# Attention with squared scores: the far quarter from a state of 153 features, score rows kept on chip

## The diff under test

Keys 0 to 511 against queries 512 to 1023 (`FAR`) are no longer scored tile by tile. For each head 153 squared features stand in: (sum over two terms)\*\*2 for 136 pairs and the 17 terms alone. GpSimd builds the key side from keys by token, TensorE sums it with the values into a state, which is turned by two transposes; ScalarE squares the query side (128 features per head, and the 25 over of four heads in one tile). What remains is cut into five quads of 512 columns for four heads. The score rows are written on chip for two groups at a time (`q_rows[k][place]`), 32 rows per head, high and low; 16-row pieces are moved by DMA from one on-chip buffer to another, and each near score is the sum of two products. The projections of values and of keys by token are made per batch, among the groups. `keep_busy` issues five, then two, 512-column products, ahead of the first score block, whose result nothing reads.

```diff
-        hi, lo = ([sb(f"{n}{k}", [P, T], F32R) for k in range(STAGES)] for n in ("hi", "lo"))
-        q_rows, k_rows = ([sb(f"{n}_rows{k}", [P, HPG // 2, T], F32R) for k in range(2)] for n in "qk")
+        q_rows, k_rows = ([[sb(f"{n}_rows{k}{place}", [P, T], F32R) for place in range(UNIT_GROUPS)] for k in range(2)] for n in "qk")
+        k_lo, k_lo_second = [sb(f"k_lo{k}", [P, T], F32R) for k in range(2)], sb("k_lo_second", [P, T], F32R)
...
+        QUADS = (((0, 0, 512),), ((1, 128, 256), (3, 384, 128), (1, 384, 128)), (), ((4, 512, 512),), ((2, 256, 256), (6, 768, 256)),
+                 ((5, 640, 256), (7, 896, 128), (5, 896, 128)))
...
         @block.sync
-            def rows(g):
...
-                        for blk in twice:
-                            sp.dma_start(stacked[gi % 2][rows_of(blk), :, :].bitcast(F32), high).then_inc(rows_in[gi % 2], LOADED)
+            def move_rows(kind, n):
...
+                if kind == "q":
+                    sp.wait_ge(high_done, high_to("q", n) + 1)
+                    for h in range(HPG):
+                        sp.dma_start(rows[0][then(h), :].bitcast(F32), q_lo[first(h), :].bitcast(F32)).then_inc(moved, LOADED)
+                        sp.dma_start(rows[1][first(h), :].bitcast(F32), q_lo[then(h), :].bitcast(F32)).then_inc(moved, LOADED)
...
         @block.tensor
+            def keep_busy(times):
+                for _ in range(times):
+                    nc.tensor.matmul(sums[:, halves[0]], wk[:, 0:P], x_T[:, halves[0]], start=True, stop=True)
...
+            def score(g, q):
+                for pair in range(HPG // 2):
+                    slot_free(pe, "quad", (g, q, pair))
...
+                to = 0
+                for tile, start, width in QUADS[q]:
+                    for term, heads in enumerate(zip(*(parts_of(g, h, tile, start, width) for h in range(HPG)))):
+                        for h, (keys, queries) in enumerate(heads):
+                            pair, bank = divmod(h, 2)
+                            mm = nc.tensor.matmul(slot_of("quad", (g, q, pair))[:, bank * BANK + to:bank * BANK + to + width], keys, queries,
+                                                  start=(term == 0), stop=(term == 1))
+                    to += width
+                mm.then_inc(scores_ready, 1)
+
+            def score_far(g):
...
+                for h in range(HPG):
+                    pair, bank = divmod(h, 2)
+                    mm = nc.tensor.matmul(slot_of("quad", (g, FAR, pair))[:, halves[bank]], sums_of_two[row_tiles[h], :],
+                                          q_rows[unit][place][row_tiles[h], halves[1]], start=True, stop=True)
...
+            def sum_states(g):
...
+                for t in range(FAR_TILES):
+                    for h in range(HPG):
+                        mm = nc.tensor.matmul(sums[row_tiles[h], BANK:BANK + FEATURES], v_strips[:, t, HPG * gi + h, :], features[:, t * HPG + h, :],
+                                              start=(t == 0), stop=(t == FAR_TILES - 1), tile_position=(0, STRIP * h))
...
+            def add_far(g):
...
+                for h in range(HPG):
+                    nc.tensor.matmul(sums[row_tiles[h], halves[1]], state[g % 2][:, 0, row_tiles[h]], of_quad(g, FAR)[:, h, :], start=True, stop=False,
+                                     tile_position=(0, STRIP * h))
+                for h in range(HPG):
+                    mm = nc.tensor.matmul(sums[row_tiles[h], halves[1]], state[g % 2][:, 1, row_tiles[h]], over[:, :], start=False, stop=False,
+                                          tile_position=(0, STRIP * h))
...
             def group(g):
+                at(g, score, 1)
+                for kind, n in next_rows(g):
+                    project_rows(kind, n)
+                at(g, add_values, 0)
+                at(g, score_far)
+                at(g - 1, add_values, 5)
+                at(g, add_values, 1)
+                at(g, score_over)
+                at(g, score, 3)
+                at(g, sum_states)
+                at(g, score, 4)
+                at(g, turn_states)
...
+                at(g, score, 5)
+                at(g, add_far)
+                at(g + 1, score, 0)
+                at(g, add_values, 3)
...
+                at(g, add_values, 4)
+
+            pe.wait_ge(w_in, LOADED)
+            project_rows("q", 0)
+            pe.wait_ge(k_in, KEYS * LOADED)
+            project_rows("k", 0)
+            project_values(0)
+            project_tokens(0)
+            keep_busy(5)
+            pe.wait_ge(c_in, CONSTANTS * LOADED)
+            sums_before(0)
+            keep_busy(2)
+            pe.wait_ge(const, 7)
+            score(0, 0)
...
         @block.gpsimd
-                for m in SHARED(g):
-                    pool.wait_ge(copied, shared_to(g, m))
-                    nc.gpsimd.tensor_tensor(probs_of(m), probs_of(m), probs_of(m), ALU.mult).then_inc(pool_squared, 1)
+            def features_of(g):
...
+                nc.gpsimd.tensor_tensor(features[:, :, 0:PAIRS].rearrange("p n (s f) -> p n s f", f=TERMS),
+                                        terms.rearrange("p n (a f) -> p n a f", a=1).to_broadcast([P, FAR_TILES * HPG, SHIFTS, TERMS]), shifted, ALU.mult)
```

More of the change, by code:

```diff
@@ L207, in attention @@
         slots = [ps(f"slot{n}") for n in range(3)]
-        tiles = slots + [sums]
         halves = [slice(n * BANK, (n + 1) * BANK) for n in range(HALVES)]
-        w_in, v_in = sem("w_in"), sem("v_in")
-        x_in = [sem(f"x{b}_in") for b in range(NB)]
+        w_in, k_in, c_in = sem("w_in"), sem("k_in"), sem("c_in")
+        x_in = [sem(f"x{b}_in") for b in range(X_BATCHES)]
         const, strips_ready = sem("const"), sem("strips_ready")
-        projected, hi_done, split, values_out = sem("projected"), sem("hi_done"), sem("split"), sem("values_out")
@@ L215, in attention @@
[L215 to L219, removed]
+        rows_projected, high_done, low_done, second_done = (sem(n) for n in ("rows_projected", "high_done", "low_done", "second_done"))
@@ L220, in attention @@
+        sums_read = [sem(f"sums_read{a}") for a in range(HALVES)]
         weight_done, strips_done = sem("weight_done"), sem("strips_done")
         y_moved, last_moved = [sem(f"y_moved{n}") for n in range(2)], sem("last_moved")
[L224 to L228, removed]
@@ L239, in attention @@
[L239 to L245, removed]
@@ L267, in jobs_of @@
-        def jobs_of(g, kind):
-            return [which for m in range(N_BLOCKS) for k, which in jobs_after(g, m) if k == kind]
-        USERS = []
-        for g in range(N_GROUPS):
-            for m in range(N_BLOCKS):
-                USERS += [("block", N_BLOCKS * g + m), *jobs_after(g, m)]
+        KEYS, CONSTANTS = 3, 7
+        rows_at = lambda kind, n: 2 * n + (n == 0) * (kind == "k") + (n > 0) * (kind == "q")
+        high_to = lambda kind, n: 3 * n + ((1, 3) if n == 0 else (3, 2))[kind == "k"]
@@ new lines, in turned_batch @@
+        def turned_batch(g):
+            return (g // GROUPS - 2,) if g % GROUPS == TURN_GROUP and g >= 2 * GROUPS else ()
+        USERS = [("q", 0), ("k", 0), ("values", 0), ("tok", 0), ("before", 0), *(("quad", (0, 0, pair)) for pair in range(HPG // 2))]
+        for g in range(N_GROUPS):
+            quad = lambda q: [("quad", (g, q, pair)) for pair in range(HPG // 2)]
+            USERS += [*quad(1), *next_rows(g), *quad(FAR), ("over", g), *quad(3), *quad(4), *(("turn", b) for b in turned_batch(g)),
+                      *(("tok", b) for b in next_batch(g, TOKEN_GROUP)), *(("out", b) for b in finished_batch(g)),
+                      *(("values", b) for b in next_batch(g, VALUE_GROUP)), *quad(5),
+                      *(("quad", (g + 1, 0, pair)) for pair in range(HPG // 2) if g + 1 < N_GROUPS),
+                      *(("before", b) for b in next_batch(g, VALUE_GROUP))]
@@ L288, in slot_free @@
             kind, which = USERS[n]
[L289 to L296, removed]
-            else:
[L298 to L315, removed]
+            if kind == "quad":
+                pe.wait_ge(squared, squares_to(*which))
+            elif kind == "over":
+                pe.wait_ge(squared, over_squares_to(which))
+            elif kind == "tok":
+                pe.wait_ge(tok_done, 4 * which + 1)
+            elif kind == "before":
+                pe.wait_ge(before_done, 3 * which + 3)
+            elif kind in ("q", "k"):
+                pe.wait_ge(low_done, rows_at(kind, which) + 1)
+            else:
+                pe.wait_ge({"values": values_out, "out": rec["att_added"], "turn": rec["x1_T_done"]}[kind], which + 1)
         def at(g, step, *args):
@@ L421, in _ @@
-            for use in range(len(PROJECTIONS) - len(tiles), len(PROJECTIONS)):
-                tile_read(pe, use)
-            def score(g, m):
-                i, a, heads = BLOCKS[m]
-                gi, keys = g % GROUPS, slice(tile(i) * P, (tile(i) + 1) * P)
-                queries = slice(from_of(i, a), (a + 1) * BANK)
```

(200 more changed lines are left out.)

662 lines of the change are left out of this document (282 added, 380 removed).

## The computation

```python
q = taylor(x @ Wq.T), k = taylor(x @ Wk.T)      # taylor(x) = [1, x/2, x*x/(4*sqrt2), pairs/4], so q.k = 1 + s + s*s/2 with s = q.k/4
y = einsum('bhtD,bhtdD->bhtd', q, cumsum(k * v))
y = y / (sum(q * cumsum(k)) + eps)
x = layernorm(x + y @ Wo.T)
x = layernorm(x + gated_recurrence(x)) ; x = layernorm(x + four_time_and_channel_mix_layers(x)) ; x = layernorm(x + ffn(x))
```

## Baseline

| | before |
|---|---|
| time, median of 2 runs | 575.17 us (575.07 to 575.27) |
| the profiled execution's own time / its span | 574.02 us / 572.2 us |
| busy PE, ACT, DVE, POOL | 502.2, 444.6, 408.6, 178.2 us |
| PE busy in 100 to 300 us | 99% |
| granted TensorE clock, 20 to 30, 30 to 40, 40 to 50, 100 to 350 us | 1.00, 0.52, 0.80, 1.00 |
| DMA share, 20 to 50 us / 100 to 300 us | 1.02 to 1.04 / 0.81 to 0.92 |

### Its profile

One profiled execution on the slowest core, in us unless ns is written; L12 is line 12 of the kernel. 1 busy time (PEld: TensorE's weight loads), 2 busy tenths in 40 slices (PEclk: granted clock), 3 DMA queues, 4 the chain that ended last, 5 costly groups with the idle time before them and its releaser, 6 DMA issues. The chain is left out here.

```text
span 572.2 us, 10567 instructions; the slowest of 8 cores (562.5 to 572.2 us)
## 1 busy us (share of the span) xinstructions
PE 502.2 (88%) x3500; PEld 272.7 (48%) x3500; DVE 408.6 (71%) x982; ACT 444.6 (78%) x756; POOL 178.2 (31%) x223
## 2 busy tenths in 40 slices
PE   3845999999999999999999998895799999995775
PEld 1622333333343433343334444353588887883554
DVE  2612566458878488875887759647899999988676
ACT  1543999999989999989998943953599899985564
POOL 9001122001221022210222101104676676756334
PEclk9957999999999999999999999897799999998998
DMA  7899988999878889888794137000000000000000
GB/s 192 218 141 238 205 177 170 161 140 174 182 162 158 122 172 201 179 128 163 103 140 76 19 79 231 2 1 0 0 2 2 2 1 2 1 2 1 0 2 18
DMA packets 22264, 56.76 MB, mean 99 GB/s; under 512 B 6209, under 2 KB 8642, under 8 KB 21954
## 3 DMA queue, kind: packets, MB, share of 16 engines
q1 hardware_dynamic: 22178, 56.03, 50.0%
q10 hardware_dynamic: 32, 0.07, 0.1%
HBM read 34.84 MB, written 17.04 MB: 91 GB/s over the span
## 5 line engine op out<-in xcount | busy, mean ns | idle before, releaser
L576 ACT ACTIVATE att_probs<-att_slot 128x1024 f32<-128x1024 f32 (+2 forms) x296 | 255.8, 986 | 21.3 <-PE att_slot L435 20.0
L473 PE MATMUL att_sums<-att_probs,att_v_strips 128*32 128x512 f32 (+3 forms) x1536 | 153.5, 498 | 0.0
L435 PE MATMUL att_slot<-att_q_rows,att_k_rows 49*128 49x512 f32 (+3 forms) x768 | 120.2, 400 | 17.0 <-DMA att_k_rows<-parts 8.5
L738 DVE SCALAR_TENSOR_TENSOR att_probs<-att_probs,att_causal 128x256 f32<-128x256 f32 x192 | 100.2, 559 | 32.3 <-ACT att_probs L576 32.1
L435 PEld LDWEIGHTS att_slot<-att_q_rows,att_k_rows 49*128 49x128 f32 x768 | 60.1, 189 | 129.2 <-ACT att_probs L576 82.1
L841 POOL TENSOR_TENSOR att_probs<-att_probs 128x1024 f32<-128x1024 f32 (+1 forms) x24 | 44.2, 1841 | 227.7 <-DVE att_probs L732 227.7
L473 PEld LDWEIGHTS att_sums<-att_probs,att_v_strips 128*32 128x32 f32 x1536 | 34.7, 109 | 49.8 <-issue 31.9
L646 DVE SCALAR_TENSOR_TENSOR att_lo<-att_slot,att_hi 128x1024 fp32r<-128x1024 f32 x16 | 19.6, 1225 | 35.2 <-ACT att_hi L561 35.2
L732 DVE COPY att_probs<-att_slot 128x1024 f32<-128x1024 f32 (+1 forms) x24 | 22.9, 956 | 23.8 <-PE att_slot L435 23.8
L561 ACT ACTIVATE att_hi<-att_slot 128x1024 fp32r<-128x1024 f32 x16 | 16.4, 1024 | 28.7 <-PE att_slot L391 17.9
L707 DVE TENSOR_TENSOR y_strips<-att_sums,att_before 128x512 f32<-128x512 f32 x32 | 21.9, 687 | 13.6 <-PE att_sums L473 13.6
(11 more groups left out here) (253 smaller groups left out, 859.7 us busy)
## 6 DMA issues: line engine op xcount, KB each, us to landing
att_q_rows<-parts SPq DMA_DIRECT2D x96, 128.0 KB, 4.5
att_k_rows<-parts SPq DMA_DIRECT2D x96, 128.0 KB, 7.3
parts<-att_hi SPq DMA_DIRECT2D x16, 512.0 KB, 4.8
parts<-att_lo SPq DMA_DIRECT2D x16, 512.0 KB, 6.3
den<-in_xT SPq DMA_DIRECT2D x4, 512.0 KB, 8.6
rec_x_in_tok<-in_x SPq DMA_DIRECT2D x4, 512.0 KB, 7.0
num<-y_strips SPq DMA_DIRECT2D x63, 32.0 KB
den<-y_strips SPq DMA_DIRECT2D x63, 32.0 KB
```

Source lines behind the costliest of these rows:

```text
L435: mm = nc.tensor.matmul(slot[:, to:to + queries.stop - queries.start], k_rows[gi % 2][rows, h, keys], q_rows[gi % 2][rows, h, queries], st ...
L473: mm = nc.tensor.matmul(sums[STRIP * h:STRIP * h + STRIP, from_:to], v_strips[:, j, HPG * gi + h, :], probs[i % RING][:, h, from_ - lo_:to ...
L576: nc.scalar.activation(probs_of(m), scores_of(g, m), ACT.Square).then_inc(squared, 1)
L738: nc.vector.scalar_tensor_tensor(diag, diag, 1.0, causal[:, None, :].to_broadcast([P, n_heads_of(m), P]), ALU.add, ALU.mult).then_inc(prob ...
```

## Timing with the edit

The edit cost 8.9% of the run time.

| | before | after |
|---|---|---|
| time, median | 575.17 us | 627.86 us |
| ratio to before | | 1.089 (95% interval 1.085 to 1.092) |
| the profiled execution's own time / its span | 574.02 / 572.2 us | 628.99 / 627.2 us |
| first score product | 35.2 us | 29.0 us |
| first sums leave / last sums leave | 65.4 / 332.1 us | 52.2 / 386.7 us |

What follows compares the result with a forecast made beforehand. The prediction took TensorE as the bound at 17.5 to 18.7 us a group (18.0 taken, 17.8 before). Fifteen groups cost 3 us, the start saves 8 and 8: 575.2 + 3 - 8 - 8 = 562 us, range 538 to 588.

Steps and rivals of the forecast that it cites:

- ScalarE has less to do: Steady group: score columns per head fall from 4608 to 3200, squares from 16.0 to 11.1 us, 13 with rounding and copies.
- TensorE's work per group, 17.5 to 18.7 us, sets the period: Steady group: TensorE becomes the bound; 18.0 us taken against 17.8 before, so 15 groups cost 3 us more.
- the named terms: TensorE per group: value and state columns 8.7 us, score products 5 to 7.5, token and value projections with two transposes over 1.
- GpSimd as a free engine: Steady group: the prediction sums ScalarE and TensorE work only and gives GpSimd no time.
- Rows moved inside the chip: Opening: on-chip moves and fewer inputs replace rows through DRAM; first score product from 35.2 to about 27 us, 8 less.
- The start: Opening up to the first sums: earlier rows save 8 us, the seven products and empty queues 7 to 8 more.
- 8 for the rows: Opening: the first score product comes at about 27 us in place of 35.2, 8 less.
- 8 for the clock: First score to first sums, clock 0.52 between 30 and 40 us: seven products and empty queues give back 7 to 8.
- The strongest way to the other side: Score blocks take two of three slots; ScalarE and TensorE alternate: 20 us a group, 592 us; slower by over 2%: 0.19.

## Afterwards

### Why the prediction was wrong

The prediction was 562 us (538 to 588), 2.3% faster; the kernel took 627.86 us against 575.17, 8.9% slower. The main cause is that two inputs come late, not that an engine has too much work. One is the state of the far keys, needed by each group of four heads: its copy stands behind a VectorE mask that takes 3.2 us longer beside a GpSimd instruction, in 13 of 16 groups (in two more a small scan is held in its place). The other is the q rows of the next two groups, queued behind eight moves of finished sums. With both taken away (the pair features made for the first group only, the q row moves ahead of the sums in odd groups) the kernel took 555.4 us: 72.5 us less than the changed kernel, more than the whole loss of 52.7.

Point by point:

- **ScalarE has less to do.** It was said that its squares fall by about a third. They fell by a sixth, from 255.8 to 202.4 us and 0.7 more a group: 13.3 us a group, where 11.1 was forecast. The sum scaled 16.0 us by all 4608 columns of a head, but 24 of the 320 blocks had been squared on other engines, and a square of 1024 columns took 1.11 us in place of 1.06. Right in direction, and worth nothing in the changed kernel: ScalarE waited 108.6 us for near scores, where it had waited 20.0.
- **TensorE's work per group, 17.5 to 18.7 us, sets the period.** This is the step that failed. The size of the work was about right: with both late inputs away a steady group took 17.5 us at a granted clock of 1.00, with TensorE busy for 241.1/15 = 16.1 us of it; value and state products held 8.5 us by their lines (8.7 forecast), score products 6.9 (5 to 7.5). The stated 17.5 to 18.7 is more than the named terms give: 8.7, 5 to 7.5 and 1 make 14.7 to 17.2, and 15.9 to 18.4 with the 1.2 us of q and k projections of before. But in the changed kernel a group took 22.3 us, with TensorE 76 to 85% busy at a clock of 0.83 to 0.97 between 100 and 350 us. The sum of work was taken for the period; the chain of the new states (sum, copy, turn, copy back, product) and the new rows were never laid out in time, though both must be in before the next group's first score.
- **GpSimd as a free engine.** Its new 2176-element product was in the diff and got no line in the sum. It takes 4.27 us and starts the moment the state sums let it, 0.9 us ahead of a mask of 0.68 us, which then takes 3.91 us. With that product left out after the first group no mask took over 1.23 us, the time of the larger of their two shapes, and the kernel took 608.8 us. The Trainium skill, SBUF — State Buffer, section "Who interferes with whom", says that a VectorE instruction with two SBUF inputs and a GpSimd instruction that reads SBUF cannot run together, and that the second to issue blocks until the first has finished. The trace agrees: the mask has two SBUF inputs and ended 0.55 us after the feature product.
- **Rows moved inside the chip.** It was counted as a gain at the start only; that the rows of later groups come in time was put at nothing. They are 20 moves for two groups, at about 0.6 us each, fewer than the 28 transfers of before, but the change puts them behind the sums where before they went ahead. TensorE waited 16.1 us for q rows. With the q rows moved ahead in odd groups alone the kernel took 599.1 us, 28.8 less. When all rows were put ahead, that wait went too, but VectorE waited 21.0 us in front of the divisions that read the moved sums, and only 7 us were gained (620.7 us).
- **The two hide each other.** Leaving out the features alone saved 19.0 us, while the wait for q rows grew from 16.1 to 30.9 us; the rows alone saved 28.8; both saved 72.5, which is 24.7 more than the sum. Part of this is the clock: after a pause TensorE ran at the lower of its two levels (a value product of 1.07 us took 1.94, a projection of 1.98 took 3.78), and with both late inputs away it held 1.00. Between the first and the last sums, with the same 3462 TensorE records each time, the two together saved 72.6 us, of which 33.1 are shorter busy time and 39.5 less idle time. Alone, leaving out the features saved 4.8 and 11.8, the rows 18.4 and 15.7. So of the 21.9 us in this stretch beyond the sum of the two, 9.9 are shorter busy time, the clock, and 12.0 are idle time, one wait inside the other.
- **The start.** A gain of about 16 us was forecast at the first sums (8 for the rows, 8 for the clock), and 13.2 was measured: 65.4 to 52.2 us. The first score came at 29.0, not at 27, and the same GpSimd product is in it: a scan of seven elements beside the first one took 3.8 us in place of 0.17, and TensorE waited 3.9 us for it. With the product in eight pieces the first score came at 26.3 us and the first sums at 46.7. The seven products that nothing reads did not pay for themselves: without them the kernel took 629.0 us.
- **The strongest way to the other side** was named as the hand-over of two slots at once, at 20 us a group. The side was right and the mechanism was not: with the hand-over unchanged and both late inputs gone, a group took 17.5 us, and ScalarE's wait for near scores between 60 and 320 us was 25.4 us in 38 places. The hand-over is therefore not what made the group longer.

With the features kept but cut into eight instructions, and the q rows ahead in odd groups, the kernel took 566.7 us, 1.4% faster than before. That is near the 562 forecast, in part by luck: a group took 18.6 us and not 18.0, 9 us more over fifteen, and the first sums came at 45.9 us, 3.5 earlier than the 16 us of gain forecast. The forecast thus described the work about rightly, and not the schedule.

### What to carry to other kernels

When a change adds an intermediate that a later product needs, write its chain with the engine and queue of each link, and ask what stands ahead of each link in that queue; engine sums give only the floor. Count a GpSimd instruction that reads SBUF as VectorE time too, for as long as it lasts, if VectorE has work with two SBUF inputs then; cut it short, or place it where VectorE is free. Where one late input hides another, take away both before judging either: here 19 and 29 us alone became 72 together. When a change rewrites a queue's issue order, compare it with the old one.

### What the runs showed of the hardware that was not expected

- VectorE gets in between two back-to-back GpSimd instructions. With one of 4.27 us the 512-element mask took up to 3.9 us; with eight of 272 elements, 6.7 us in all, no mask of either shape took more than 1.85 us.
- Very small instructions are held as well. The scan of seven elements over the token sums takes 0.17 us; with the single feature product it took up to 4.07 us, with the product in eight pieces 0.24 us at most.
- A move of 64 KB from one on-chip buffer to another cost the issuing queue about 0.6 us, the same as one of 32 KB, and landed 2.3 to 2.4 us after issue (median). Sixteen in a row took the queue 10.5 us, about half a group.
- The same 3462 TensorE records took 274.2 us of busy time with 60.3 us of idle time among them, at a mean granted clock of 0.89, and 241.1 us with 20.8, at 1.00.
